# Prologue order, score row pitch and last reads of a fused attention and expert kernel

### Which function is being tuned?

```python
xn = layernorm(x)                                  # x: (8, 4096, 1024)
Q, K, V = xn @ Wq.T + bq, xn @ Wk.T + bk, xn @ Wv.T + bv
attn = softmax(Q @ K.T / 32) @ V
e = argmax(x @ gate_w.T)                           # one of 8 experts for each row
out = x + attn + (x + x @ expert_w[e].T)
```

### What does the change do?

Two x tiles are asked for at once instead of four; tiles 2, 3 and 4 each go behind the landing of a Wv chunk (0, 2, 4), and tile 5 goes ahead of the first store. Tiles 6 and 7 get statistics groups of their own, and Wq and Wk chunks are asked for one group later. TensorE turns tile 1 before its first V matmuls and takes the chunks for tiles 0 and 1 together; ScalarE copies both turned tiles ahead of the bias copy. Block 0's query rows lie 320 elements apart instead of 257. The two last reads have a semaphore each, and the last 256 rows are finished in five pieces instead of four, the last two of 256 columns.

```diff
-GROUPS = [(i,) for i in range(6)] + [(i, i + 1) for i in range(6, NT, 2)]
-STAT_AFTER = {1: 5, 2: 6, 3: 7, 5: 8}
-STAT_AFTER.update({i: i // 2 + 6 for i in range(6, NT - 6, 2)})
+GROUPS = [(i,) for i in range(8)] + [(i, i + 1) for i in range(8, NT, 2)]
+STAT_AFTER = {0: (5,), 2: (6,), 3: (7,), 4: (8,), 5: (9,)}
+STAT_AFTER.update({i: (i // 2 + 7,) for i in range(6, NT - 6, 2)})
+PIECES = ((0, 0, 512), (0, 512, 512), (1, 0, 512), (1, 512, 256), (1, 768, 256))
...
-    Q0 = at("Q0", [128, 8 * 257], BF16, RB + 32768)
+    Q0 = at("Q0", [128, 8 * 320], BF16, RB + 32768)
...
# SyncE
-            for i in range(4):
+            load_x(0)
+            load_x(1)
+            for i, k in ((2, 0), (3, 2), (4, 4)):
+                sy.wait_ge(ld_wv[k], 16)
                 load_x(i)
-            sy.wait_ge(ld_wv[4], 16)
-            load_x(4)
             sy.wait_ge(ld_wv[6], 16)
+            load_x(5)
             store_xn(0)
-            load_x(5)
...
-            sy.dma_start(fin[:, 0:D], ...).then_inc(ld_fin, 16)
-            sy.dma_start(fin[:, D:2 * D], ...).then_inc(ld_fin, 16)
+            sy.dma_start(fin[:, 0:D], ...).then_inc(ld_fin[0], 16)
+            sy.dma_start(fin[:, D:2 * D], ...).then_inc(ld_fin[1], 16)
...
# GpSimd
-                if k >= 6:
-                    load_wqk(k - 6)
-                if k >= 16:
-                    if k == 16:
+                if k >= 7:
+                    load_wqk(k - 7)
+                if k >= 17:
+                    if k == 17:
                         g.wait_ge(v_gx, 1)
-                    load_wqk(k - 3)
+                    load_wqk(k - 4)
...
# VectorE, at the end
-            v.wait_ge(ld_fin, 32)
-            for n in range(4):
-                q, h = divmod(n, 2)
-                v.wait_ge(t_fin, max(n, 1))
-                if n == 0:
-                    v.wait_ge(v_l, NB)
+            v.wait_ge(v_l, NB)
+            for n, (q, o, w) in enumerate(PIECES):
+                v.wait_ge(t_fin, (1, 1, 2, 3, 3)[n])
+                v.wait_ge(ld_fin[q], 16)
...
# ScalarE
             small(0)
             norm(0)
+            small(1)
+            norm(1)
+            keep(0)
+            keep(1)
             a.wait_ge(t_bv, 1)
             a.copy(bvb[:], pS[:]).then_inc(a_bv, 1)
-            keep(0)
-            small(1)
-            norm(1)
             small(2)
-            keep(1)
             norm(2)
+            keep(2)
             small(3)
-            keep(2)
             norm(3)
             keep(3)
...
                 if i == 6:
+                    small(7)
                     norm(7)
...
# TensorE
             turn(0)
-            t.wait_ge(a_xnT, 1)
-            for dc in range(3):
-                t.wait_ge(ld_wv[dc], 16)
-                vmm(0, dc)
             turn(1)
+            for i in range(2):
+                t.wait_ge(a_xnT, i + 1)
+                for dc in range(3):
+                    if i == 0:
+                        t.wait_ge(ld_wv[dc], 16)
+                    vmm(i, dc)
             t.wait_ge(ld_wv[3], 16)
-            vmm(0, 3)
-            t.wait_ge(a_xnT, 2)
-            for dc in range(4):
-                if dc == 2:
-                    turn(2)
-                vmm(1, dc)
+            for i in range(2):
+                vmm(i, 3)
+            turn(2)
             t.wait_ge(ld_wv[4], 16)
             for i in range(2):
                 vmm(i, 4)
             t.wait_ge(a_xnT, 3)
             t.wait_ge(a_bv, 1)
             for dc in range(5):
-                if dc == 3:
-                    turn(3)
                 vmm(2, dc)
             for dc in range(5, 8):
                 t.wait_ge(ld_wv[dc], 16)
                 for i in range(3):
                     mm = vmm(i, dc)
                     if dc == 7:
                         mm.then_inc(t_V, 1)
+                if dc == 6:
+                    turn(3)
...
-                        out, rows = pO3[1 - j % 2][:, kt, 0:257], Q03
+                        out, rows = pO3[1 - j % 2][:, kt, 0:257], Q03[:, :, 0:257]
```

More of the change, by code:

```diff
@@ L293, in build_nc @@
         st_out = sem("st_out")
-        ld_fin = sem("ld_fin")
+        ld_fin = [sem(f"ld_fin{q}") for q in range(2)]
         t_fin = sem("t_fin")
@@ L417, in _ @@
             sy.wait_ge(st_y[1], 16 * 19)
-            sy.dma_start(fin[:, 0:D], out_h[S - 256:S - 128, :]).then_inc(ld_fin, 16)
-            sy.dma_start(fin[:, D:2 * D], out_h[S - 128:S, :]).then_inc(ld_fin, 16)
-            for n in range(4):
-                q, h = divmod(n, 2)
+            sy.dma_start(fin[:, 0:D], out_h[S - 256:S - 128, :]).then_inc(ld_fin[0], 16)
+            sy.dma_start(fin[:, D:2 * D], out_h[S - 128:S, :]).then_inc(ld_fin[1], 16)
+            for n, (q, o, w) in enumerate(PIECES):
                 sy.wait_ge(v_fin, n + 1)
[L423 to L426, removed]
+                sy.dma_start(out_h[S - 256 + q * 128:S - 128 + q * 128, o:o + w],
+                             fin[:, q * D + o:q * D + o + w]).then_inc(st_fin, 16)
+            sy.wait_ge(st_fin, 16 * len(PIECES))
         @blk.gpsimd
@@ L644, in _ @@
                                 op=Alu.add).then_inc(v_V, 1)
-                if i in STAT_AFTER:
-                    stat(STAT_AFTER[i])
+                for k in STAT_AFTER.get(i, ()):
+                    stat(k)
                 if i == 8:
@@ L939, in _ @@
                     route(ROUTE_AT[c])
-            v.wait_ge(ld_fin, 32)
-            for n in range(4):
-                q, h = divmod(n, 2)
-                v.wait_ge(t_fin, max(n, 1))
-                if n == 0:
-                    v.wait_ge(v_l, NB)
-                v.scalar_tensor_tensor(fin[:, n * 512:(n + 1) * 512],
-                                       pO[q][:, h * 512:(h + 1) * 512], linv[:, q:q + 1],
-                                       fin[:, n * 512:(n + 1) * 512],
+            v.wait_ge(v_l, NB)
+            for n, (q, o, w) in enumerate(PIECES):
+                v.wait_ge(t_fin, (1, 1, 2, 3, 3)[n])
+                v.wait_ge(ld_fin[q], 16)
+                f = fin[:, q * D + o:q * D + o + w]
+                v.scalar_tensor_tensor(f, pO[q][:, o:o + w], linv[:, q:q + 1], f,
                                        op0=Alu.mult, op1=Alu.add).then_inc(v_fin, 1)
@@ L971, in norm @@
             def norm(i):
-                if i < 6:
+                if i < 8:
                     a.wait_ge(p_nmr, i + 1)
                 elif i % 2 == 0:
-                    a.wait_ge(p_nmr, i // 2 + 4)
+                    a.wait_ge(p_nmr, i // 2 + 5)
                 if i >= 4:
@@ L1015, in _ @@
                 if i == 6:
+                    small(7)
                     norm(7)
                 if i >= 6 and i % 2 == 0 and i + 2 < NT:
-                    small(i // 2 + 4)
+                    small(i // 2 + 5)
                 if i >= 6 and i + 2 < NT:
```

### What did one profiled run look like?

One profiled execution on the slowest core, in us unless ns is written; L12 is line 12 of the kernel. 1 busy time (PEld: TensorE's weight loads), 2 busy tenths in 40 slices (PEclk: granted clock), 3 DMA queues, 4 the chain that ended last, 5 costly groups with the idle time before them and its releaser, 6 DMA issues.

```text
span 1359.8 us, 24667 instructions; the slowest of 8 cores (1355.5 to 1359.8 us)
## 1 busy us (share of the span) xinstructions
PE 1330.5 (98%) x8750; PEld 818.6 (60%) x8750; DVE 886.3 (65%) x1378; ACT 573.3 (42%) x767; POOL 440.6 (32%) x395
## 2 busy tenths in 40 slices
PE   6999999999999999999999999999999999999998
PEld 3455444467666666666666666666666666666653
DVE  3798688767788887878878643645454454545363
ACT  4666233434443443434434243434344343434342
POOL 1011000002543545435443424333433333343431
PEclk9999999999999999999999999999999999999999
DMA  9997668852567767876653234555645564555546
GB/s 222 280 251 181 167 194 228 256 169 79 130 135 164 148 134 138 156 162 141 137 106 74 82 66 80 117 86 138 113 94 84 139 135 92 113 84 122 79 62 132
DMA packets 59051, 185.99 MB, mean 137 GB/s; under 512 B 15569, under 2 KB 15953, under 8 KB 56338
## 3 DMA queue, kind: packets, MB, share of 16 engines
q0 software_dynamic: 28768, 86.29, 38.5%
q1 hardware_dynamic: 25984, 83.40, 19.1%
q10 hardware_dynamic: 4178, 14.72, 3.0%
HBM read 202.70 MB, written 87.29 MB: 213 GB/s over the span
## 4 chain that ended last, share of the span: by engine, by line
PE 88%; DVE 3%; DMA 3%; DVEq 2%; issue 1%; ACT 1%; ACTq 0%; POOL 0%; SPq 0%; POOLq 0%
PE pO L1279 29%; PE pS L1262 29%; PE pE L1330 10%; PE pO L1243 5%; PE pO L1161 5%; PE pS L1243 3%; PE pS L1161 2%; PE pO L1219 2%; PE pO L1262 1%; PE pE L1322 1%; DVEq L699 1%; DMA Wv<-wvT 1%; DMA xin<-x 1%; DVE run L700 1%; DMA fin<-out 1%
## 5 line engine op out<-in xcount | busy, mean ns | idle before, releaser
L1279 PE MATMUL pO<-V,ring 128*128 128x512 bf16 x2016 | 476.0, 379 | 2.7 <-ACT stag L1098 2.5
L1262 PE MATMUL pS<-Qb,xnT 128*128 128x256 bf16 x3840 | 458.2, 273 | 2.8 <-DVE run L700 1.9
L1262 PEld LDWEIGHTS pS<-Qb,xnT 128*128 128x128 bf16 x3840 | 374.6, 98 | 94.2 <-issue 5.3
L700 DVE TENSOR_TENSOR run<-run,pS 128x512 f32<-128x512 f32 x225 | 154.7, 688 | 319.4 <-ACT ring L1117 312.1
L1117 ACT COPY ring<-pS 128x512 f32<-128x512 f32 x240 | 140.7, 586 | 462.7 <-PE pS L1262 448.2
L1279 PEld LDWEIGHTS pO<-V,ring 128*128 128x128 bf16 x2016 | 195.5, 98 | 199.3 <-issue 6.9
L622 DVE SCALAR_TENSOR_TENSOR dump<-px,nmean,G 128x1024 uint8<-128x1024 f32 x192 | 258.8, 1348 | 23.9 <-DMA px<-x 4.9
L774 DVE TENSOR_TENSOR ring<-ring,pM 128x1024 f32<-128x1024 f32 x128 | 155.2, 1214 | 3.1 <-issue 3.0
L514 POOL DMA_INDIRECT We<-s_W,widx x78 | 86.9, 1114 | 216.3 <-PE pE L1330 144.5
L1129 ACT ACTIVATE ring<-ring,cst_s 128x1024 bf16<-128x1024 f32 x128 | 147.6, 1154 | 5.6 <-DVE ring L774 5.5
L1330 PE MATMUL pE<-We,xgT 128*128 128x512 bf16 x624 | 147.4, 379 | 0.0
(11 more groups left out here) (159 smaller groups left out, 986.6 us busy)
## 6 DMA issues: line engine op xcount, KB each, us to landing
px<-x SPq DMA_DIRECT2D x64, 512.0 KB, 5.2
xin<-x SPq DMA_DIRECT2D x32, 512.0 KB, 6.6
s_W<-ewp POOLq DMA_DIRECT2D x32, 512.0 KB, 8.5
out<-px SPq DMA_DIRECT2D x32, 512.0 KB, 5.8
out<-stag POOLq DMA_DIRECT2D x30, 512.0 KB, 7.1
s_xnb<-xnb SPq DMA_DIRECT2D x32, 256.0 KB, 5.2
s_Q<-Qst ACTq DMA_DIRECT2D x14, 512.0 KB, 6.7
Qb<-s_Q ACTq DMA_DIRECT2D x14, 512.0 KB, 5.5
```

The lines of the kernel that those rows point to most:

```text
L700: v.tensor_tensor(rn, rn, ps, op=Alu.max).then_inc(v_max, 1)
L1262: mm = t.matmul(out, xnT4[:, 2 * k + kt, dc, :], rows[:, dc, :], start=(dc == 0), stop=(dc == 7))
L1279: mm = t.matmul(pO[q][:, h * 512:(h + 1) * 512], ptile(c, kt, q), V3[:, 2 * k + kt, h * 512:(h + 1) * 512], start=(k + kt == 0), stop=(k = ...
```

### How fast was the old version?

| what | value |
|---|---|
| median of 3 runs | 1363.0 us (1361.5 to 1363.1) |
| profiled execution, its own time | 1361.38 us |
| its span on the slowest core (core 3) | 1359.8 us |
| spans of the 8 cores | 1355.5 to 1359.8 us |
| PE busy | 1330.5 us, 98% of the span |
| DVE, ACT, POOL busy | 886.3, 573.3, 440.6 us |
| PE busy in 0 to 20, 20 to 40, 40 to 60, 60 to 80, 80 to 100 us | 10.24, 18.26, 19.25, 18.86, 20.00 us |
| DMA share in the same stretches | 0.90, 0.94, 0.99, 0.97, 0.91 |

### Faster or slower?

Run time stayed within half a per cent, up by 0.32%.

The changed kernel is slower: 1367.16 us (median of 8 runs) against 1363.05 us for the kernel before on the same chip, ratio 1.0032 (95% interval 1.0022 to 1.0043), which is some 4.4 us. The forecast was 1359.8 us. The profiled execution took 1366.1 us, its slowest core (core 6) had a span of 1364.5 us; the eight spans are 1359.6 to 1364.5 us.

What follows compares the result with a forecast made beforehand. TensorE, busy 98% of the span, was taken as the bound, so only its idle stretches could give time. 1363.0 - 1.7 (start) + 0.4 (given back) - 1.1 (block 0) - 0.8 (end) = 1359.8 us, 8 in 10 between 1356.8 and 1362.8.

Steps and rivals of the forecast that it cites:

- a microsecond there moves all that follows: Whole kernel: TensorE is busy 98% of the span; a microsecond won in its idle stretches moves all that follows.
- the first chunks land 2 to 4 us sooner: Start: with tiles 2 and 3 held back, the first Wv chunks should land some 2 to 4 us sooner.
- 1.7 us won at the start: Start, up to the first complete V tile: 1.7 us won of the 28.97 us.
- 19 us, a floor for the turn of tile 2: Start: tile 2, asked for behind chunk 0, cannot be turned much before 19 us, against 20.90 before.
- The 4.4 us from landing to normalised copy: Start: time from an x tile's landing to the end of its normalised copy, 4.4 us in the kernel before.
- 0.4 us given back for DMA and tile 7's small step: Start: DMA share above 0.9 and one more small step for tile 7 in ScalarE's order lose 0.4 us.
- 1.1 us for block 0: Block 0's scores: aligned rows win 1.1 us of 2.1 us; the rest is the wider tile and waits on VectorE.
- the 0.26 us: Block 0's scores: 32 matmuls took 3.75 us at 257 columns, 3.49 us at 256 aligned; 8 such pairs give 2.1 us.
- 0.8 us at the end: End: VectorE begins after the first read, and the last piece is half as long; 0.8 us won, TensorE's last result limiting.
- The way to slower: Start: tile 2 and later tiles land late, TensorE stands at turns, about 1364.5 us; chance of slower 0.11.

### Why was the prediction wrong?

The main cause of the slowdown is that tile 2 of x is asked for only when Wv chunk 0 has landed. It came in at 18.1 to 19.3 us instead of 11.6 to 12.6 us on the eight cores, TensorE stood 3.9 to 5.3 us at its turn, and all work of the kernel behind it moved by 3.2 us. Of these, 2.4 us are the later turn (23.5 against 21.1 us, medians), and the rest is mainly the clock, which fell behind the wait. Putting the old x requests back in the changed kernel gave a ratio to the kernel before of 1.0007 (0.9997 to 1.0017), against 1.0032 (1.0022 to 1.0043) with the new ones; the new requests alone in the kernel before gave 1.0027 (1.0016 to 1.0039); and with tile 2 alone asked for at once, the first V copy, the mark for the end of the start, came at 29.35 us instead of 32.35, so that one request holds 3.0 of the 3.2 us (the ratio of the whole was 1.0024, 0.9997 to 1.0051, and settles nothing). The other losses come with the new groups of statistics, 1.3 us in the first stage and 0.4 us in the long one; block 0 and the end gave 0.2 and 0.3 us back.

Step by step:

- The prediction said that TensorE's idle time at the start bounds the kernel and that a microsecond there moves all that follows. Right for a loss: the first V copy moved by 3.2 us, the last by 4.5, and the first score of block 0 by as much. It is not right that a microsecond won there is kept: with the old requests and old groups and the new order of turns, the first V copy started 0.55 us sooner (28.6 against 29.15 us), the last at 146.5 against 146.4 us, and the kernel's ratio was 0.9997 (0.9985 to 1.0008). In such a run VectorE waited 7.33 us for a tile that landed at 57.3 us, and TensorE 1.68 us for VectorE; in the kernel before the tile landed at 58.26 us, and TensorE waited 1.14 us.
- The prediction said that with tiles 2 and 3 held back the first chunks land 2 to 4 us sooner. Right for the first ones: on core 3 chunk 2 had landed by 13.09 us instead of 16.14, chunk 4 by 17.83 instead of 19.50, and chunk 6 at 23.0 us as before. So the chunks gained 3.1 us early and nothing by the seventh.
- The prediction counted 1.7 us won at the start: this is the step that failed, in sign. It took 19 us, a floor for the turn of tile 2, as the likely case. The 4.4 us from landing to normalised copy were right (19.15 to 22.17 + 1.24 = 23.41, 4.3 us on the slowest core). But a turn at 19 us needs a landing near 19 - 4.4 = 14.6 us, and the time that the tile itself needs from its request to its landing was not in the sum. It was asked for at 10.34 us and landed at 19.15 us, 8.8 us later, so the turn was at 23.66 us. An estimate from the kernel before would have come near: there an x tile takes 7.6 us from issue to landing (median of 0 to 30 us on core 6), and 10.3 + 7.6 + 4.4 = 22.3 us. The diff shows why no other work could fill the gap: TensorE's program has the turn of tile 2 behind chunk 3 and ahead of everything else, and it had used up chunks 0 to 3 for both tiles by about 19.6 us. Chunk 4 was in by 18.78 us on that core, but its four matmuls stand behind the turn; another order was not tried.
- The DMA side of that step: holding tiles 2 and 3 back did not make bytes fewer. The DMA share was 1.02 and 1.06 on the slowest core from 16 to 20 and from 20 to 24 us, so what one load gained another lost. The Trainium skill, "DMA: Bandwidth & Descriptors", section "Queues, rings and completion order", says that each DMA engine takes turns between the queue rows it has work for, packet by packet. The trace is in keeping with it: while tile 2 was under way, from 10.34 to 19.15 us, chunks 2 and 4 landed too.
- What the prediction did not have at all: the clock. After the wait the granted clock was 0.57 to 0.80 on average from 24 to 28 us, where it was 1.00 before. With the wait filled by 14 matmuls that nobody reads it stayed at 1.00 on seven of eight cores, and the distance from the turn of tile 2 to the first V copy was 7.9 us on these seven, 8.8 us on the eighth, and 8.5 to 9.2 us in the changed kernel. So the fall cost 1.0 us at the median core. The kernel took 1.0018 (1.0008 to 1.0028) of the time before instead of 1.0032 (1.0022 to 1.0043); these intervals overlap. The Trainium skill, "TensorE: Matmul & The Clock Gate", "What's actually happening", puts it as "the default state is throttled, and activity releases the throttle"; the fall behind the idle stretch, and its absence on seven cores when the stretch is filled, agree.
- 0.4 us given back for DMA and tile 7's small step: the mechanism was right, the term was too small. It measured 1.3 us (116.9 to 118.2 us between the first and the last V copy), and with the old groups put back it was 116.9 us again. ScalarE copies turned tile 7 only behind the small step and the normalising of tile 8, and TensorE waits 1.09 us for it instead of 0.33. Another 0.4 us was lost in the long stage (982.6 to 983.0 us), in each kernel with the new groups and in none with the old ones; why stays open.
- 1.1 us for block 0: mis-sized. It was 0.2 us (31.2 to 31.0). 32 matmuls took 3.68 us instead of 3.75, so the 0.26 us that separate them from the 256-column ones are mostly not the row distance. What the rest is was not tried.
- 0.8 us at the end: mis-sized, 0.3 us (5.9 to 5.7 us, means rounded, from the last matmul's start to the end). VectorE's wait of 1.98 us for the reads did go, but it was largely parallel to TensorE's last products: from the end of the last matmul to the end of the last piece it was 1.5 us before and 1.1 us after on the slowest core. The span ends some 5 us behind the last piece in both. Here only the traces speak; the end was not tried alone.
- The way to slower was named, with tiles late among the Wv chunks and TensorE at the turns, at 1364.5 us, but with a chance of 0.11. It was the case that came, and dearer by the clock and the groups.

### What carries over to other kernels?

When a load is put behind the landing of another, work out the new landing time of that load itself, and then look at what stands behind it in each engine's fixed order; a floor for a time is not its likely value. Here a wait of 3.9 to 5.3 us on TensorE cost about 1.0 us more than its length, as the clock fell behind it. A gain at the start of a stage that is fed by busy DMA engines can be lost at a later load that does not come sooner by as much.

### What did the runs show of the hardware that was not expected?

The four late-ending cores of an execution need longer from their last score to their end than the others: 57.2 to 57.8 us against 54.7 to 55.5 us in the kernel before. Of cores 0 and 1, of 2 and 3, of 4 and 5, and of 6 and 7 the longer one is the one that came later to its last score: on cores 0 and 1 of the kernel before, last scores at 1301.0 and 1301.8 us are followed by 55.5 and 57.2 us. It holds for 31 of the 32 such pairs in the eight profiled executions, and in the one left the two differ by 0.1 us. So in these runs the core that is behind loses up to 3 us more at the end. Why was not tried.

At the start of the changed kernel the matmuls at 14.1 to 17.9 us follow each other every 0.43 us, as their weight loads on core 6 show, and from there on at twice that rate, though the windows list the granted clock as 1.00 up to 24 us.

```profile
16.17 0.15 PEld L1161 LDWEIGHTS pO<-Wv,xnT 128*128 128x128 bf16 x1 [0.28 <-issue]
16.60 0.15 PEld L1161 LDWEIGHTS pO<-Wv,xnT 128*128 128x128 bf16 x1 [0.28 <-issue]
...
17.88 1.23 PEld L1161 LDWEIGHTS pO<-Wv,xnT 128*128 128x128 bf16 x6 [0.28 <-issue]
```
The spacing of the matmuls is the safer sign in the first microseconds.
